# A fill signalled in three parts instead of two, and another order of TensorE's turn, in a two-layer sequence kernel

## The chip, the cores and the metric

The kernel runs on one core of one Trainium2 chip. The metric is the device time of one execution in microseconds (us). The engines are PE (TensorE; PEld is its weight load), DVE (VectorE), ACT (ScalarE), POOL (GpSimd) and SP (SyncE, which here only issues transfers). POOL issues transfers too, on a queue of its own (q0); SP's are on q1. Both are served by the same 16 DMA engines.

## The reference, cut to what matters

Eight sequences of 256 tokens, each token 256 wide, go through two layers. What the change touches lies in layer 0: attention, then a mixture of 64 experts of which each token picks 8.

```python
x = L0_attn_x                                   # (8, 256, 256)
x = x + attn0(layernorm(x))
x = x + moe(layernorm(x))                       # C = 512 places per expert
x = x + attn1(x_normed)
x = x + gated_ffn(layernorm(x))
...
# inside moe, with N = 2048 tokens
scores, idx = top_k(softmax(logits), 8)
pos   = arange(P) - starts[e_sorted]            # place of a token in its expert's list
valid = pos < C
xbuf  = zeros((E, C, D)).at[e_sorted, pos].set(x[tok_sorted], mode='drop')
```

Places in an expert's list go to tokens in their order. So the 256 tokens of the first sequence reach places 0 to 255 of an expert at most, the first 128 tokens of the second sequence places up to 383, and all of the second sequence places up to 511.

## The kernel before

**Stages.** Layer 0 handles the sequences one after the other, in nine turns of a software pipeline written out by hand (`turn(b, ...)` on PE, ACT, DVE and POOL; b from 0 to 8). Then comes a stage over the 64 experts, then layer 1. The expert stage starts when every token's row is in the expert buffer `y_rows` in HBM (64 experts of 512 rows of 1 KB, 33.5 MB).

**The fill.** `y_rows` has to be zero where no token is placed. At the start POOL sets the tile D1 to zero and SP writes it out in 32 transfers of 1 MB (L365). Transfer j clears rows 16j to 16j+15 of every expert, so the first 16 clear places 0 to 255 and the last 16 places 256 to 511. The first 16 count the semaphore `low_rows_cleared` up, the last 16 `high_rows_cleared`. 

**The scatters.** For each sequence POOL issues 16 indirect transfers (L426, `a_scatter`), one for each of two tiles of 128 tokens and each of the 8 picks: 128 rows of 1 KB, whose row numbers come from DVE (`scat`, L1430; semaphore `a_scat`). In POOL's turn b the scatters of sequence b-2 stand beside one small operation, the reciprocal root `rsqrt` (L434) that DVE waits for in the second layer norm of sequence b-1 (`a_norm2`). In turns 2, 6, 7 and 8 three scatters come ahead of `rsqrt`, in turns 3 to 5 none. In turn 2 the first scatter waits for `low_rows_cleared`, in turn 3 the first scatter waits for `high_rows_cleared`; scatters of later sequences come behind these on the same queue. After the ninth turn the 16 scatters of the last sequence follow. `all_sent` waits for all of them; PE, SP and POOL start the expert stage behind it.

**A turn.** In turn b the pipeline holds three sequences. "Ahead" is b+1: PE transposes its normed rows (`a_trans`, L542), ACT and DVE split them in a high and a low part (`a_xT`, `a_xlo` L1308), PE makes queries and keys (L571) and values (L582, L583). "Front" is b: PE makes scores in three groups (`a_scores(b, 0..2)`: L615, L611, L615), DVE multiplies each group by a decay mask (`a_mask`: L1332, L1328, L1332), PE attends (`a_attend(b, 0)` and `(b, 1)`, L630) and ACT copies the result (`a_oT`). "Back" is b-1: PE projects out and adds the residual (`a_out`, L595 to L597), ACT copies it (`a_x1`), DVE takes mean and variance (`a_stats2`, to L1263), POOL the root, DVE scales (`a_norm2`, L1271), PE transposes (`a_back2`, L542) and makes the router's logits (`a_logits`, L644), DVE picks 8 experts (`a_select`, from L1350), PE counts ranks (`a_rank`, L653, L654), DVE works out the places (`a_places`, `a_slots1` to `a_slots3`, L1377 to L1430).

`a_back2` and `a_trans` of the next turn write the same PSUM bank, bank 0; `a_trans(b+1)` therefore waits until `a_places(b-2)` has read it. Values, queries and the projection share bank 2: `a_out(b-1)` waits until ACT has copied the values of b out (`a_vals`), and DVE's and ACT's splits of the next sequence wait until the values have been multiplied.

Of the kernel before, what the change touches and what calls it, by code (L numbers as in the profile page):

```python
# [24 lines left out]
E, TOPK, FE = 64, 8, 96  # L25
# [79 lines left out]
def build(nc, x, consts, ids, w0, b0qk, b0v, w0out, b0out, slopes0, gatew, moe_in, moe_down,  # L105
          slopes1, w1, norm1, identity, out,
          xhat_rows, slot_ids, y_rows):
    with ExitStack() as ctx:
# [163 lines left out]
        a_sel_steps a_ntop a_exp a_selb a_rank_ps a_pos_steps a_slot_steps a_scat zeros_ready low_rows_cleared high_rows_cleared  # L272
# [77 lines left out]
        def _(sp):  # L350
# [10 lines left out]
            pieces = y_rows.rearrange("(e h j n) d -> h j e (n d)", h=2, j=ROW_FILLS // 2, n=n)  # L361
            for h, done in enumerate(("low_rows_cleared", "high_rows_cleared")):
                for j in range(ROW_FILLS // 2):
                    zeros = D1[E * (j % 2):E * (j % 2 + 1)].rearrange("p a b -> p (a b)")
                    sp.dma_start(pieces[h, j], zeros).then_inc(S[done], 16)  # L365
# [65 lines left out]
        def rsqrt(pool, ready, done, v, r, n):  # L431

            pool.wait_ge(S[ready], n)
            pool.tensor_tensor(r, v, half[:, 0:v.shape[-1]], ALU.pow).then_inc(S[done], 1)  # L434

        @block.gpsimd
        def _(pool):
# [7 lines left out]
            def turn(b, back, send):  # L445

                first = 0 if 3 <= b <= 5 else 3
                if send and first:
                    if b == 2:
                        pool.wait_ge(S["low_rows_cleared"], 16 * (ROW_FILLS // 2))  # L450
                    a_scatter(pool, b - 2, range(first))
                if back:
                    rsqrt(pool, "a_var2", "a_rstd2", var2[:], rstd2[:], b)
                if send:
                    if b == 3:
                        pool.wait_ge(S["high_rows_cleared"], 16 * (ROW_FILLS // 2))
                    a_scatter(pool, b - 2, range(first, TB * TOPK))
# [79 lines left out]
        def _(pe):  # L537
# [119 lines left out]
            def turn(b, front, ahead, back):  # L657
# [13 lines left out]
                if front:  # L671
                    a_attend(b, 0)
                    a_scores(b, 2)
                if ahead:
                    a_value(b + 1)
# [5 lines left out]
                if back:  # L681
                    a_rank(b - 1)

# [265 lines left out]
        def _(act):  # L949
# [83 lines left out]
            def turn(b, front, ahead, back):  # L1033
# [4 lines left out]
                if ahead:  # L1038
                    a_query(b + 1)
                    a_keys(b + 1)  # L1040
                    a_vals(b + 1)
# [3 lines left out]
                if front:  # L1045
                    a_oT(b)

# [12 lines left out]
            act.wait_ge(S["high_rows_cleared"], 16 * (ROW_FILLS // 2))  # L1060
# [716 lines left out]
```

## Time and profile before

| | |
|---|---|
| three runs | 1445.44, 1446.8, 1448.21 us; median 1446.8 us |
| the profiled execution | 1444.59 us, of it the span of the core 1442.9 us |
| busy share of the span | PE 90%, PEld 80%, DVE 69%, ACT 55%, POOL 31% |
| layer 0 | until about 264 us of the span |
| mean granted TensorE clock | 0.963 of full speed |

Times are from the span's start. A row of a timeline is: start, duration, engine, line, operation, tiles, shapes, count, and in brackets how long the engine had been idle before it and what it waited for. "issue" means that the profile shows no wait. Rows of the DMA view are: queue, packets, MB moved, and the share of 16 engines' time.

### The profile page before, as it was taken

The page shows a single profiled execution, that of the slowest core. Times are in us where ns is not written, and L with a number is a line of the kernel's source. Part 1 is how long each engine was busy: PE and PEld are TensorE (multiplying, and loading weights), DVE is VectorE, ACT ScalarE, POOL GpSimd, SP SyncE. Part 2 cuts the span into 40 slices and gives each one's busy share as a digit, 9 for nine tenths or more (in the row PEclk, how much of TensorE's full clock was granted, in tenths as well). Part 3 has the DMA queues.
Part 4 walks back from the last instruction along what each step waited for, and adds up shares of the span by engine and source line. Part 5 has one row for each costly group of instructions (what it writes and reads, how often), then busy time and mean ns, then how long its engine had stood idle before and what let it go on. Part 6 is the DMA issues. An engine that isn't in the chain of part 4 may idle for free.

```text
span 1442.9 us, 28718 instructions
## 1 busy us (share of the span) xinstructions
PE 1295.6 (90%) x9260; PEld 1155.5 (80%) x9260; DVE 999.3 (69%) x2071; ACT 797.7 (55%) x1543; POOL 454.1 (31%) x490
## 2 busy tenths in 40 slices
PE   4687870599999999769999999999999999999998
PEld 3465650488888888659999999899899998998997
DVE  5687875277777777656767668677677686776665
ACT  4222212266666666436666666666666666666664
POOL 1046777310011111235226225333252162251110
PEclk9999985799999999979999999999999999999999
DMA  8992232399888989631001001000010010110000
GB/s 305 423 364 95 99 112 96 126 296 304 291 296 295 304 303 301 229 111 35 11 15 53 1 29 39 16 29 22 15 47 4 22 44 2 31 33 1 8 1 9
DMA packets 58383, 173.67 MB, mean 120 GB/s; under 512 B 10064, under 2 KB 26960, under 8 KB 56144
## 3 DMA queue, kind: packets, MB, share of 16 engines
q1 hardware_dynamic: 35952, 103.61, 20.3%
q0 software_dynamic: 21504, 67.13, 14.8%
q10 hardware_dynamic: 864, 2.12, 0.4%
q8 instruction: 37, 0.61, 0.2%
q14 instruction: 26, 0.21, 0.0%
HBM read 86.83 MB, written 85.98 MB: 120 GB/s over the span
## 4 chain that ended last, share of the span: by engine, by line
PE 65%; DVE 12%; DMA 10%; issue 5%; ACT 4%; SPq 2%; POOL 1%; DVEq 0%; ACTq 0%; POOLq 0%
PE bank L795 17%; DMA experts<-in_moe_in 9%; PE bank L800 9%; PE bank L847 6%; PE bank L784 6%; PE bank L830 4%; PE bank L820 4%; PE bank L888 3%; PE bank L714 3%; PE bank L831 2%; PE bank L821 2%; DVE W L1328 1%; DVE experts L1504 1%; DVE experts L1517 1%; ACT experts_r L972 1%
## 5 line engine op out<-in xcount | busy, mean ns | idle before, releaser
L795 PE MATMUL bank<-layer_r 128*128 128x256 f32 x2048 | 308.2, 288 | 9.3 <-issue 4.9
L1308 DVE TENSOR_TENSOR layer_r<-W,layer_r 128x1024 fp32r<-128x1024 f32 (+2 forms) x229 | 256.4, 1120 | 48.0 <-ACT layer_r L1128 48.0
L795 PEld LDWEIGHTS bank<-layer_r 128*128 128x128 f32 x2048 | 266.2, 191 | 14.0 <-issue 12.8
L1128 ACT ACTIVATE layer_r<-W 128x1024 fp32r<-128x1024 f32 (+2 forms) x226 | 221.6, 981 | 60.0 <-PE bank L847 37.4
L526 POOL TENSOR_TENSOR layer<-layer 128x256 f32<-128x256 f32 x120 | 87.3, 727 | 423.3 <-ACT layer L1203 422.8
L714 PE MATMUL bank<-experts_r 128*96 128x512 f32 x768 | 194.9, 403 | 3.7 <-DVE experts_r L1492 3.2
L496 POOL DMA_INDIRECT rows<-y_rows,sidx x128 | 170.5, 1332 | 55.2 <-issue 33.1
L800 PE MATMUL bank<-layer_r 128*128 128x256 f32 x1024 | 175.4, 283 | 0.0
L714 PEld LDWEIGHTS bank<-experts_r 128*96 128x96 f32 x768 | 121.8, 164 | 52.9 <-issue 7.6
L426 POOL DMA_INDIRECT y_rows<-W x128 | 130.4, 1018 | 65.5 <-issue 57.4
L800 PEld LDWEIGHTS bank<-layer_r 128*128 128x128 f32 x1024 | 145.6, 192 | 0.0
L471 POOL DMA_DIRECT2D experts<-y_rows x64 | 34.5, 539 | 291.4 <-PE bank L702 289.3
L1186 ACT ACTIVATE layer<-bank 128x512 f32<-128x512 f32 x128 | 76.5, 598 | 79.4 <-PE bank L800 78.8
L847 PE MATMUL bank<-layer_r 128*128 128x256 f32 x672 | 107.6, 296 | 0.0
L727 PEld LDWEIGHTS bank<-experts_r 96*128 96x128 f32 x768 | 100.3, 189 | 8.6 <-DVE experts_r L1510 1.4
L1486 DVE TENSOR_TENSOR experts_r<-bank,experts_r 128x512 fp32r<-128x512 f32 x128 | 81.8, 679 | 31.1 <-ACT experts_r L1069 31.1
L727 PE MATMUL bank<-experts_r 96*128 96x256 f32 x768 | 102.0, 282 | 1.2 <-DVE experts_r L1510 1.2
L784 PE MATMUL bank<-layer_r 128*128 128x512 f32 x384 | 96.2, 400 | 0.2
L1616 DVE TENSOR_TENSOR layer<-bank,D 128x256 f32<-128x256 f32 x128 | 54.2, 423 | 55.5 <-PE bank L821 55.5
L1308 DVE TENSOR_TENSOR layer_r<-layer,layer_r 128x256 fp32r<-128x256 f32 x176 | 74.4, 423 | 20.0 <-ACT layer_r L972 20.0
L1069 ACT ACTIVATE experts_r<-bank 128x512 fp32r<-128x512 f32 x128 | 68.2, 585 | 35.6 <-PE bank L702 35.6
L1624 DVE SCALAR_TENSOR_TENSOR layer<-layer,bank 128x256 f32<-128x256 f32 x128 | 53.7, 420 | 49.2 <-ACT layer L1203 42.4
(143 smaller groups left out, 2296.7 us busy)
## 6 DMA issues: line engine op xcount, KB each, us to landing
y_rows<-D SPq DMA_DIRECT2D x32, 1024.0 KB, 39.1
experts<-y_rows POOLq DMA_DIRECT2D x64, 512.0 KB, 4.3
y_rows<-experts SPq DMA_DIRECT2D x64, 512.0 KB, 4.4
W<-in_w SPq DMA_DIRECT2D x32, 416.0 KB, 5.2
experts<-in_moe_in SPq DMA_DIRECT2D x64, 192.0 KB, 4.7
experts<-in_moe_down SPq DMA_DIRECT2D x64, 96.0 KB, 4.4
y_rows<-W POOLq DMA_INDIRECT x128, 2.4
rows<-y_rows,sidx POOLq DMA_INDIRECT x128, 3.0
```

Of the source, the lines that this page charges most:

```text
L426: pool.indirect_dma_start(y_rows, bass.IndirectOffsetOnAxis(ap=scat[b % SENDS][:, c:c + 1].bitcast(U32), axis=0), xh2[b % SENDS][:, c // T ...
L496: pool.indirect_dma_start(rows[:, at, :], None, y_rows, bass.IndirectOffsetOnAxis(ap=sidx[:, c:c + 1].bitcast(U32), axis=0), bounds_check= ...
L526: pool.tensor_tensor(ssq, ssq, sq[h % 2], ALU.add).then_inc(S["d_ssq"], 1)
L714: ins = pe.matmul(bank[2 + 2 * s + w][0:FE, :], W[s][:, at:at + FE], x_[s][:, c, :], start=(n == 0), stop=(n == 3 * DC - 1))
L727: ins = pe.matmul(bank[6 + n][:, t * D:(t + 1) * D], h[s][0:FE, q * P:(q + 1) * P], W[s][0:FE, WE:], start=(k == 0), stop=(k == 2))
L784: ins = pe.matmul(bank[1 + n % 6][:, :], x_[:, c, t * P:(t + 1) * P], W[s][:, c * 512:(c + 1) * 512], start=(k == 0), stop=(k == 3 * DC - 1))
L795: pe.matmul(out, Whi1[s][:, c * step + at:c * step + at + P], x_[:, c, :], start=(n == 0 and c == 0 and x_ is hi), stop=False, skip_group_ ...
L800: ins = pe.matmul(out, Wlo1[s][:, c * step + at:c * step + at + P], hi[:, c, :], start=False, stop=(c == DC - 1), skip_group_check=True)
L847: ins = pe.matmul(bank[7][:, t * D:(t + 1) * D], g[h % 2][:, t * P:(t + 1) * P], W[h % 2][:, HW:] if W else out_weights(h), start=(h == 0 ...
L1128: nc.scalar.activation(Whi1[i % 2][:, 0:W.shape[1]], W, ACT.Copy).then_inc(S["d_whi"], 1)
L1308: return nc.vector.tensor_tensor(dst, src, hi.bitcast(F32), ALU.subtract)
L1486: nc.vector.tensor_tensor(xlo[s][:, c, :], bank[c][:, :], xhi[s][:, c, :].bitcast(F32), ALU.subtract).then_inc(S["b_xlo"], 1)
```

## The change

The fill keeps its 32 transfers in the same order; their semaphores become three. The first 16 count `low_rows_cleared` as before, the next 8 `third_rows_cleared`, the last 8 `last_rows_cleared`. On POOL, turn 3 waits for the third quarter, issues three scatters of sequence 1, takes the root of sequence 2, issues the other five scatters of sequence 1's first tile, and only then waits for the last quarter. In turns 4 to 8 the root now comes ahead of all 16 scatters. On PE, the third group of scores moves ahead of `a_attend(b, 0)`, and the values of the next sequence move to the turn's end. ACT copies the values at its turn's end too. No instruction that computes is added or taken away.

```diff
@@ fill, SP
-            pieces = y_rows.rearrange("(e h j n) d -> h j e (n d)", h=2, j=ROW_FILLS // 2, n=n)
-            for h, done in enumerate(("low_rows_cleared", "high_rows_cleared")):
-                for j in range(ROW_FILLS // 2):
-                    zeros = D1[E * (j % 2):E * (j % 2 + 1)].rearrange("p a b -> p (a b)")
-                    sp.dma_start(pieces[h, j], zeros).then_inc(S[done], 16)
+            pieces = y_rows.rearrange("(e j n) d -> j e (n d)", j=ROW_FILLS, n=n)
+            for j in range(ROW_FILLS):
+                zeros = D1[E * (j % 2):E * (j % 2 + 1)].rearrange("p a b -> p (a b)")
+                done = ("low_rows_cleared", "low_rows_cleared", "third_rows_cleared",
+                        "last_rows_cleared")[4 * j // ROW_FILLS]
+                sp.dma_start(pieces[j], zeros).then_inc(S[done], 16)
@@ turn, POOL
-                first = 0 if 3 <= b <= 5 else 3
+                first = 3 if b < 4 else 0
+                if b == 2:
+                    pool.wait_ge(S["low_rows_cleared"], 16 * (ROW_FILLS // 2))
+                if b == 3:
+                    pool.wait_ge(S["third_rows_cleared"], 16 * (ROW_FILLS // 4))
                 if send and first:
-                    if b == 2:
-                        pool.wait_ge(S["low_rows_cleared"], 16 * (ROW_FILLS // 2))
                     a_scatter(pool, b - 2, range(first))
                 if back:
                     rsqrt(pool, "a_var2", "a_rstd2", var2[:], rstd2[:], b)
+                if send and b == 3:
+                    a_scatter(pool, b - 2, range(first, TOPK))
+                    pool.wait_ge(S["last_rows_cleared"], 16 * (ROW_FILLS // 4))
+                    first = TOPK
                 if send:
-                    if b == 3:
-                        pool.wait_ge(S["high_rows_cleared"], 16 * (ROW_FILLS // 2))
                     a_scatter(pool, b - 2, range(first, TB * TOPK))
@@ turn, PE
                 if front:
+                    a_scores(b, 2)
                     a_attend(b, 0)
-                    a_scores(b, 2)
-                if ahead:
-                    a_value(b + 1)
                 if back:
                     a_back2(b - 1)
                     a_logits(b - 1)
...
                 if back:
                     a_rank(b - 1)
+                if ahead:
+                    a_value(b + 1)
@@ turn, ACT
                     a_keys(b + 1)
-                    a_vals(b + 1)
                 if back:
                     a_back2(b - 1)
                     a_exp(b - 1)
                 if front:
                     a_oT(b)
+                if ahead:
+                    a_vals(b + 1)
```

ACT's later wait for the fill, ahead of `decay(1, ...)` behind its ninth turn, becomes two waits for the two new semaphores.

On POOL, in turns 2 to 4, the order before was this (L426 is one scatter, L434 the root; `x13` counts equal rows):

```order
L426 DMA y_rows<-W1 32768x256 [waits low_rows_cleared,a_scat]
L426 DMA y_rows<-W1 32768x256 x2
L434 TENSOR_TENSOR rstd2<-var2,half 128x2 [waits a_var2]
L426 DMA y_rows<-W1 32768x256 x13
L434 TENSOR_TENSOR rstd2<-var2,half 128x2 [waits a_var2]
L426 DMA y_rows<-W1 32768x256 [waits high_rows_cleared,a_scat]
L426 DMA y_rows<-W1 32768x256 x15
L434 TENSOR_TENSOR rstd2<-var2,half 128x2 [waits a_var2]
```

And it is now, in the same turns (L427 is the scatter, L435 the root):

```order
L427 DMA y_rows<-W1 32768x256 [waits low_rows_cleared,a_scat]
L427 DMA y_rows<-W1 32768x256 x2
L435 TENSOR_TENSOR rstd2<-var2,half 128x2 [waits a_var2]
L427 DMA y_rows<-W1 32768x256 x13
L427 DMA y_rows<-W1 32768x256 [waits third_rows_cleared,a_scat]
L427 DMA y_rows<-W1 32768x256 x2
L435 TENSOR_TENSOR rstd2<-var2,half 128x2 [waits a_var2]
L427 DMA y_rows<-W1 32768x256 x5
L427 DMA y_rows<-W1 32768x256 [waits last_rows_cleared]
L427 DMA y_rows<-W1 32768x256 x7
L435 TENSOR_TENSOR rstd2<-var2,half 128x2 [waits a_var2]
```

Eight of the 16 scatters of sequence 1 now stand ahead of the wait for the end of the fill, and the root of sequence 2 stands behind three of them.

On PE, in the middle of turn 1, from the keys of sequence 2 to the logits of sequence 0, the order before was this:

```order
L571 MATMUL bank<-layer_r 128x256 x12
L630 MATMUL bank<-layer,W 32x256 x4
L630 MATMUL bank<-W 32x128 x4
L630 MATMUL bank<-layer,W 32x256 x4
L630 MATMUL bank<-W 32x128 x4
L615 MATMUL bank<-W 128x512 x4
L582 MATMUL bank<-layer_r 128x256 x6
L583 MATMUL bank<-W,ident 128x256
L582 MATMUL bank<-layer_r 128x256 x6
L583 MATMUL bank<-W,ident 128x256
L542 MATMUL bank<-ident,W 128x128 x4
L644 MATMUL bank<-W 128x64 x4
```

And it is now, over the same stretch (L620 are the scores, L635 the attention, L547 the transposes, L649 the logits):

```order
L576 MATMUL bank<-layer_r 128x256 x12
L620 MATMUL bank<-W 128x512 x4
L635 MATMUL bank<-layer,W 32x256 x4
L635 MATMUL bank<-W 32x128 x4
L635 MATMUL bank<-layer,W 32x256 x4
L635 MATMUL bank<-W 32x128 x4
L547 MATMUL bank<-ident,W 128x128 x4
L649 MATMUL bank<-W 128x64 x4
```

The scores stand ahead of the attention, and nothing stands any more between the attention and the transposes of `a_back2`.

The values now stand on PE between the ranks (L658, L659) that end the turn's back part and the transposes (L547) and scores (L620) that begin turn 2:

```order
L658 MATMUL bank<-sel_b,before_b 128x64
L659 MATMUL bank<-seen_b,ones_b 128x64
L658 MATMUL bank<-sel_b,before_b 128x64
L659 MATMUL bank<-seen_b,ones_b 128x64
L587 MATMUL bank<-layer_r 128x256 x6
L588 MATMUL bank<-W,ident 128x256
L587 MATMUL bank<-layer_r 128x256 x6
L588 MATMUL bank<-W,ident 128x256
L547 MATMUL bank<-ident,W 128x128 x4
L620 MATMUL bank<-W 128x512 x4
```

Before, the ranks were followed by the transposes at once.

## Rows read from the trace of the kernel before

**Rows 1.** POOL's timeline, 78 to 134 us, scatters L426 and roots L434:

```profile
78.73 1.19 POOL L426 DMA_INDIRECT y_rows<-W  x1 [20.92 <-issue]
...
98.98 0.97 POOL L426 DMA_INDIRECT y_rows<-W  x1 [0.30 <-issue]
...
112.87 1.04 POOL L426 DMA_INDIRECT y_rows<-W  x1 [6.84 <-DMA y_rows<-D]
...
133.22 0.74 POOL L434 TENSOR_TENSOR rstd<-var,half 128x2 f32<-128x2 f32 x1
```

**Rows 2.** POOL's timeline, from the root after 133.22 to the last scatter:

```profile
155.22 0.74 POOL L434 TENSOR_TENSOR rstd<-var,half 128x2 f32<-128x2 f32 x1
...
263.33 0.97 POOL L426 DMA_INDIRECT y_rows<-W  x1 [0.30 <-issue]
```

**Rows 3.** PE's timeline, its first work of the expert stage:

```profile
265.90 7.01 PE L549 MATMUL bank<-ident 128*128 128x128 f32 x44 [33.34 <-DMA y_rows<-W]
```

**Rows 4.** DMA view, 60 to 78 us: queue, packets, MB, share of 16 engines:

```profile
q1 hardware_dynamic: 580, 7.55, 99.5%
```

**Rows 5.** DMA view, 84 to 102 us:

```profile
q1 hardware_dynamic: 403, 5.24, 78.4%
q0 software_dynamic: 389, 1.09, 21.1%
```

**Rows 6.** DMA view, 79 to 113 us:

```profile
q1 hardware_dynamic: 656, 8.45, 66.5%
q0 software_dynamic: 768, 2.10, 20.5%
```

**Rows 7.** PE's timeline, turn 1, and turn 2 to the end of its projection:

```profile
61.15 0.64 PE L630 MATMUL bank<-layer,W 128*32 128x256 f32 x8 [1.00 <-DVE W L1328]
...
62.59 1.14 PE L615 MATMUL bank<-W 32*128 32x512 f32 x8
63.66 0.98 PE L582 MATMUL bank<-layer_r 128*128 128x256 f32 x6
...
66.05 0.60 PE L542 MATMUL bank<-ident,W 128*128 128x128 f32 x4
67.45 1.10 PE L644 MATMUL bank<-W 128*128 128x64 f32 x8 [0.80 <-ACT W L972]
...
72.33 0.63 PE L542 MATMUL bank<-ident,W 128*128 128x128 f32 x4 [1.34 <-DVE W L1384]
...
77.09 0.59 PE L597 MATMUL bank<-X,ident 128*128 128x256 f32 x2
```

**Rows 8.** DVE's timeline, turn 0, the third mask:

```profile
37.30 2.48 DVE L1332 TENSOR_TENSOR layer<-bank,W 128x512 f32<-128x512 f32 x4 [2.81 <-PE bank L615]
```

**Rows 9.** DVE's timeline, turn 1, from the scaling to the row numbers:

```profile
60.92 0.72 DVE L1271 TENSOR_SCALAR W<-X,mv,rstd 128x256 f32<-128x256 f32 x2
63.74 2.48 DVE L1332 TENSOR_TENSOR layer<-bank,W 128x512 f32<-128x512 f32 x4 [2.10 <-PE bank L615]
...
68.60 0.29 DVE L1350 COPY W<-bank 128x128 f32<-128x128 f32 x1 [1.72 <-PE bank L644]
...
77.49 0.17 DVE L1430 CAST W<-W 128x16 int32<-128x16 f32 x1
```

**Rows 10.** DVE's timeline, sequence 1's row numbers, variances of sequences 1, 2, 3:

```profile
81.75 0.17 DVE L1263 TENSOR_SCALAR var<-mv 128x2 f32<-128x2 f32 x1
...
100.82 0.17 DVE L1430 CAST W<-W 128x16 int32<-128x16 f32 x1
...
105.06 0.17 DVE L1263 TENSOR_SCALAR var<-mv 128x2 f32<-128x2 f32 x1
...
129.42 0.17 DVE L1263 TENSOR_SCALAR var<-mv 128x2 f32<-128x2 f32 x1
```

**Rows 11.** PE's timeline, turn 3, the first group of scores:

```profile
96.56 2.09 PE L615 MATMUL bank<-W 32*128 32x512 f32 x8
```

**Rows 12.** Busy time in a stretch; granted clock is the third number from the end:

```profile
96.00:99.00 3.00, 3.00 (x12) 1.17 (x12) 2.90 (x6) 0.60 (x1) 2.08 (x4) 0.50 1.01 340
```

More of the change, by code:

```diff
@@ L271, in build @@
         a_out_ps a_x1 a_xh2 a_x2T_ps a_x2T a_log_ps a_logit a_ln_steps a_var a_rstd a_ln2_steps a_var2 a_rstd2
-        a_sel_steps a_ntop a_exp a_selb a_rank_ps a_pos_steps a_slot_steps a_scat zeros_ready low_rows_cleared high_rows_cleared
+        a_sel_steps a_ntop a_exp a_selb a_rank_ps a_pos_steps a_slot_steps a_scat zeros_ready low_rows_cleared third_rows_cleared last_rows_cleared
         b_x_ps b_xhi b_xlo b_whi b_wlo b_dhi b_dlo
@@ L1059, in _ @@
                 turn(b, b < NB, b + 1 < NB, b > 0)
-            act.wait_ge(S["high_rows_cleared"], 16 * (ROW_FILLS // 2))
+            act.wait_ge(S["third_rows_cleared"], 16 * (ROW_FILLS // 4))
+            act.wait_ge(S["last_rows_cleared"], 16 * (ROW_FILLS // 4))
             decay(1, D1, "decay1_exp", range(H1))
```

## The prediction

> **What bounds the kernel now.** I began with the chain of work that ended last, saw that up to 264 us it runs through layer 0 and ends there in POOL's scatters, and then read POOL's timeline. The reader is to see three stretches in it. From 78.73 us POOL issues sequence 0's 16 scatters, the last at 98.98; it started when DVE had the row numbers, at 77.66 [rows 1, 9]. From 99.95 to 112.87 it idles but for one root, the last 6.84 us of it for the fill [rows 1]. From 112.87 on it is without a gap until the last scatter at 263.33, 150.5 us [rows 1, 2]. PE's first work of the expert stage had waited 33.34 us for these scatters [rows 3], and SP and POOL wait for them too, so what comes after 264 us moves with the last scatter as one piece. In this last stretch 16 scatters take 20.35 us (112.87 to 133.22), 1.27 us each; a turn with its root takes 22.0 (133.22 to 155.22, the rest being the root and one slow scatter) [rows 1, 2].
>
> So layer 0 ends at: release of the fill's wait, plus the POOL work still undone then.
>
> **The change, part by part.**
>
> *The split of the fill.* Eight of sequence 1's scatters may go before the fill's end. The work left behind the wait falls by 8 x 1.27 = **10.2 us**, if POOL gets those eight issued before the release, and if nothing behind it becomes later than POOL. Its two other waits must not hold. The third quarter: the last eight transfers are 8.39 MB, and from 79 us to the end the fill's queue moved 8.45 MB [rows 6]; so the third quarter is through at about 79 us, before it is asked for. The row numbers of sequence 1: next step.
>
> *PE's order.* In turn 0 the third mask waited 2.81 us for its scores [rows 8]. These now stand ahead of the attention, and DVE's next statistics, which lead through POOL's root to the transposes of turn 1, start 2.8 us earlier. In turn 1 the logits start at 67.45. Between the attention (61.15) and its transposes (66.05) stood the scores, 62.59 to 63.66, 1.07 us, and the values, 63.66 to 66.05, 2.39 us [rows 7]. Both are gone from there: 3.46 us. I take 0.2 off, because the last group of scores must wait for the last piece of the mask before it: 3.3. DVE can use it: its third mask no longer waits 2.10 us [rows 9]. The values go behind the ranks, where PE waited 1.34 us for DVE anyway [rows 7]; the other 1.05 us lie beside the 5.3 us (72.33 to 77.66) in which DVE still works out row numbers [rows 7, 9]. So the first row numbers come 2.8 + 3.3 = 6.1 us earlier, at 71.6; the first scatter at 72.6; sequence 0's last scatter ends at 93.8. Sequence 1's numbers, at 100.99 [rows 10], gain 3.3 once more: 91.6, in time. Three scatters later, at 97.8, POOL wants the variance of sequence 2, which was there at 105.23 [rows 10] and gains the same 9.4: 95.8, in time. The five others are out at about 105, well ahead of the release. The root's place behind three scatters thus costs nothing: it comes some 7 us before its variance was even there until now.
>
> *The release itself.* Scatters that start 6.1 us earlier share the DMA engines with the fill 6.1 us longer. Alone the fill moved 7.55 MB in 18 us, 0.419 MB/us [rows 4]; beside the scatters 5.24 MB in 18 us, 0.291 MB/us, while they moved 1.09 MB, 0.061 MB/us [rows 5]. It loses 0.128 MB/us. Over 6.1 us that is 0.78 MB, made up at 0.291 MB/us: 2.7 us, release at 115.6. The bounds: 0, if the scatters are served no earlier than before though issued earlier; below zero is excluded, since nothing is taken from the engines before the fill's end. The upper bound is that all eight extra scatters are served before it: each carried 2.10/16 = 0.131 MB [rows 6], together 1.05 MB, at 0.128/0.061 = 2.1 MB of fill lost for each: 2.2 MB, at 0.419 MB/us 5.3 us. I take 2.7, because the scatters already on the queue keep it busy until the fill's end in both kernels, so that only the earlier start counts.
>
> In rows 5 the two queues passed 403 and 389 packets, one for one. The Trainium skill says the same (page "DMA: Bandwidth & Descriptors", section "Queues, rings and completion order"): an engine takes turns between its queues, packet by packet. It speaks against a part of this change: whatever brings scatters forward delays the fill that POOL waits for. If each scatter packet cost the fill one packet of full length, 6.1 us would cost 4.1 us, and the sum would be 6.1 us; the rows' 2.7 stand, because the scatters' packets are smaller.
>
> *The turns behind the release.* POOL now sets the pace at 22.0 us a turn, if each root finds its variance ready. From the scaling of one sequence (60.92) to the next variance (81.92) DVE took 21.0 us [rows 9, 10]; 2.10 and 1.72 of it were waits for scores and logits [rows 9], which go. 17.2 remain, 18 with the root. That leaves 4 us of slack in each turn. PE's part of this loop now holds the values' 2.39 us. Counted from the scaling: logits begin at 0.72 + 0.1 + 1.40 = 2.2; ranks end 3.54 us later (67.45 to 70.99, where the 1.34 us began), at 5.8; the values at 8.2; the next transposes, scores and projection take 5.35 us (72.33 to 77.68), to 13.5; ACT's copy of 0.6 us ends at 14.2 [rows 7, 9]. DVE asks for that copy at about 16: row numbers out at 16.7 - 3.8 = 12.9, then a split of 0.6 and a mask of 2.5 [rows 9]. Covered, by 1.8 us there and 4 us at POOL. In turns 6 to 8 the root stands ahead of three scatters that it followed before: 3.8 us earlier for DVE, and free for POOL while the 4 us hold. ACT's later copy of the values lies between the values and the projection, 0.7 us, within the same cover. The two waits on ACT are met long before.
>
> *Sum.* -10.2 + 2.7 = **-7.5 us**. The last scatter starts at 255.8. Against the profiled execution, 1444.59 us, that is 1437.1; this execution lies 2.2 us under the median of the three runs, and against the median it is 1446.8 - 7.5 = **1439.3 us**.
>
> **The rivals.**
>
> *A. The fill is held up to the upper bound.* For it: the queues alternate strictly [rows 5]. Against it: the scatters were queued up to the end before, too. -10.2 + 5.3 = -4.9: 1441.9 us.
>
> *B. The fill is not held up.* For it: beside the fill the scatters get a sixth of the bytes, so that an early start may bring them little. Against it: the fill's own loss in rows 5. -10.2: 1436.6 us.
>
> *C. PE's order doesn't shorten the turns.* Then the root of turn 4 waits for sequence 3's variance, at 129.59 [rows 10], where POOL would want it at 115.6 + 10.2 = 125.8: 3.8 us of the gain go, and as much as 2 more in the next turns. For it: only the waits of rows 8 and 9 speak for shorter turns, and a wait of 0.80 us for ACT stays in each. About 1443.0 to 1445.0 us, most of it no change.
>
> *D. Slower: the values in the loop, on a slow TensorE.* In turn 3 the first scores took 2.09 us at a granted clock of 0.50 (1.2 GHz), where the third scores of turn 1, eight matmuls of the same shape, took 1.14 [rows 7, 11, 12]. PE had just waited for DVE. If POOL's pace leaves PE waiting at each turn, and its clock stays low through the turn, its work in the loop (logits 1.10, attention 1.44, values 2.39, transposes to projection 5.35: 10.3 us) becomes 1.83 times as long, 8.5 us more. The mechanism decides once that growth passes 1.8 + 4 = 5.8 us: beyond it POOL waits for the variance in every turn. At the full 8.5 us it is 2.7 us a turn, over the four turns from root 4 to root 8 11 us: -7.5 + 11 = +3.5, 1450.3 us. Against it: the slow stretch of turn 3 cost little, since the variances lie 23.3 and 24.4 us apart around it [rows 10]; and each wait that PE keeps is near 1 us.
>
> **How the numbers follow.** My forecast (a gain of 6 to 9 us) 57%, A 15%, B 12%, C 10%, D 6%. What a measurement of this kernel tells from no change is about 0.2%, 2.9 us: below 1443.9 is faster, above 1449.7 slower. Forecast, A, B and a fifth of C make 86% faster; the rest of C 8% the same; D 6% slower. The range takes in A and B with the 1.4 us by which the runs lie about their median: 1436.6 - 1.1 = 1435.5 and 1441.9 + 1.6 = 1443.5. C for the most part and D stay outside.
>
> **What would show it.** POOL's first scatter near 72.6 us; eight scatters of sequence 1 out by about 105; then an idle stretch ended by the fill at 115.6 (113 in B, 118 in A); from there no idle before any root, and the last scatter near 255.8. PE's first work of the expert stage 7.5 us earlier, and the distance from there to the end unchanged. DVE's waits of 2.10 and 1.72 us for scores and logits gone in the early turns, and waits for POOL's root in their place later. The forecast is wrong if a root waits for DVE behind the release (C, D), if the release moves by more than 5 us, or if the stretch behind 264 us doesn't keep its length.

## The result, and the profile after

| | before | after |
|---|---|---|
| median (lowest to highest), us | 1446.12 (1445.03 to 1448.21) | 1431.91 (1430.40 to 1434.12) |
| ratio, 95% interval | | 0.9904 (0.9893 to 0.9916) |
| profiled execution, its span, us | 1444.59, 1442.9 | 1432.64, 1430.9 |
| mean granted TensorE clock | 0.963 | 0.964 |

The change is faster, by 14.2 us in this measurement. The forecast had the sign right and the size wrong: 7.5 us were expected, and 1431.91 lies 3.6 us below the range. Four more measurements of the same kernel, below, gave ratios from 0.9916 to 0.9935, on their mean 0.9925, 10.8 us; the mean of all five is 0.9921, 11.4 us.

POOL's timeline after answers to [rows 1, 2]: the first scatter, the roots (L435), the last scatter ahead of the wait and the first behind it, and the last of all.

```profile
75.57 1.19 POOL L427 DMA_INDIRECT y_rows<-W  x1 [18.38 <-issue]
...
79.34 0.76 POOL L435 TENSOR_TENSOR rstd<-var,half 128x2 f32<-128x2 f32 x1
...
101.01 0.75 POOL L435 TENSOR_TENSOR rstd<-var,half 128x2 f32<-128x2 f32 x1
...
107.26 0.98 POOL L427 DMA_INDIRECT y_rows<-W  x1 [0.30 <-issue]
113.65 1.96 POOL L427 DMA_INDIRECT y_rows<-W  x1 [5.41 <-DMA y_rows<-D]
...
124.58 0.74 POOL L435 TENSOR_TENSOR rstd<-var,half 128x2 f32<-128x2 f32 x1
...
145.98 0.76 POOL L435 TENSOR_TENSOR rstd<-var,half 128x2 f32<-128x2 f32 x1
...
210.14 0.76 POOL L435 TENSOR_TENSOR rstd<-var,half 128x2 f32<-128x2 f32 x1
...
252.82 0.98 POOL L427 DMA_INDIRECT y_rows<-W  x1 [0.30 <-issue]
```

The shape is the one that was forecast. Eight scatters of sequence 1 are out by 108.24 us, then POOL idles until the fill ends, and behind that no root waits for DVE. The wait ends 0.8 us later than before (113.65 against 112.87), the last scatter comes 10.5 us earlier (252.82 against 263.33). Root 3, which waited for DVE before, comes without a wait (101.01). From the timeline of before:

```profile
105.31 0.72 POOL L434 TENSOR_TENSOR rstd<-var,half 128x2 f32<-128x2 f32 x1 [5.37 <-DVE var L1263]
```

Behind the release DVE's scaling waits for the root in all five turns, 1.65 to 6.00 us; before it did so in four of five. In DVE's timeline, the variance of sequence 3, which lies ready 3.5 us ahead of its root, and the scaling of sequences 3 and 7:

```profile
120.88 0.17 DVE L1270 TENSOR_SCALAR var<-mv 128x2 f32<-128x2 f32 x1
...
125.36 0.74 DVE L1278 TENSOR_SCALAR W<-X,mv,rstd 128x256 f32<-128x256 f32 x2 [1.65 <-POOL rstd L435]
...
211.01 0.74 DVE L1278 TENSOR_SCALAR W<-X,mv,rstd 128x256 f32<-128x256 f32 x2 [6.00 <-POOL rstd L435]
```

PE's first work of the expert stage, against [rows 3], and the two queues from 79 to 113 us, against [rows 6]:

```profile
255.38 6.84 PE L554 MATMUL bank<-ident 128*128 128x128 f32 x38 [37.21 <-DMA y_rows<-W]
```

```profile
q1 hardware_dynamic: 599, 7.75, 63.0%
q0 software_dynamic: 1054, 2.89, 29.0%
```

The expert stage starts 10.5 us earlier (255.38 against 265.90). In the same 34 us the scatters' queue moved 2.89 MB instead of 2.10.

Turn 1 on PE and on DVE, against [rows 7 and 9]. First PE, from the start of the turn to its logits, the scores L620, the attention L635, the projection L600:

```profile
46.24 1.11 PE L547 MATMUL bank<-ident,W 128*128 128x128 f32 x4 [4.39 <-DVE W L1309]
47.28 2.09 PE L620 MATMUL bank<-W 32*128 32x512 f32 x8
49.31 2.08 PE L600 MATMUL bank<-W 128*128 128x256 f32 x4
...
52.51 1.03 PE L600 MATMUL bank<-W 128*128 128x256 f32 x4
...
56.73 1.17 PE L616 MATMUL bank<-W 32*128 32x256 f32 x16
...
59.45 2.10 PE L620 MATMUL bank<-W 32*128 32x512 f32 x8
61.49 0.64 PE L635 MATMUL bank<-layer,W 128*32 128x256 f32 x8
...
64.27 1.10 PE L649 MATMUL bank<-W 128*128 128x64 f32 x8 [0.69 <-ACT W L977]
```

And the start of the same turn before, to its first projection (L595 is L600 now):

```profile
48.21 1.12 PE L542 MATMUL bank<-ident,W 128*128 128x128 f32 x4 [6.87 <-DVE W L1302]
...
51.28 1.15 PE L595 MATMUL bank<-W 128*128 128x256 f32 x4
```

Then DVE after: the third mask of turn 0 (L1339), the second mask, the scaling, the third mask and the first work on the logits in turn 1, and sequence 0's row numbers.

```profile
35.32 2.48 DVE L1339 TENSOR_TENSOR layer<-bank,W 128x512 f32<-128x512 f32 x4 [0.22 <-PE bank L620]
```

```profile
57.90 2.48 DVE L1335 TENSOR_TENSOR W<-bank,W 128x512 f32<-128x512 f32 x4 [1.48 <-PE bank L616]
60.30 0.73 DVE L1278 TENSOR_SCALAR W<-X,mv,rstd 128x256 f32<-128x256 f32 x2
60.94 2.48 DVE L1339 TENSOR_TENSOR layer<-bank,W 128x512 f32<-128x512 f32 x4
...
65.42 0.29 DVE L1357 COPY W<-bank 128x128 f32<-128x128 f32 x1 [1.35 <-PE bank L649]
...
74.32 0.18 DVE L1437 CAST W<-W 128x16 int32<-128x16 f32 x1
```

The third masks wait no longer (2.81 and 2.10 us before, 0.22 and none now), but DVE's wait for the logits shrank from 1.72 to 1.35 us only, and the scaling comes 0.62 us earlier, not 2.8 [rows 9].

### The profile page after: what moved, and what is told of

The parts are those of the page before. It is cut to its first block, busy times and chain, and to the rows that moved or that the text cites. A ratio compares the mean times of both kernels' runs of the same rounds, so it can differ in the third digit from the quotient of the medians.

```text
span 1430.9 us, 28719 instructions
## 1 busy us (share of the span) xinstructions
PE 1298.4 (91%) x9260; PEld 1156.8 (81%) x9260; DVE 999.2 (70%) x2071; ACT 799.4 (56%) x1543; POOL 453.8 (32%) x490
## 4 chain that ended last, share of the span: by engine, by line
PE 66%; DMA 9%; issue 8%; POOL 6%; DVE 6%; ACT 3%; SPq 1%; another core or an unknown queue 0%; POOLq 0%; DVEq 0%; ACTq 0%
PE bank L800 17%; PE bank L805 9%; DMA experts<-in_moe_in 7%; PE bank L852 7%; PE bank L789 6%; POOL y_rows L427 5%; PE bank L719 4%; PE bank L835 4%; PE bank L825 4%; PE bank L893 3%; PE bank L826 2%; PE bank L836 2%; PE bank L732 2%; PE bank L707 1%; PE bank L576 1%
## 5 line engine op out<-in xcount | busy, mean ns | idle before, releaser
L427 POOL DMA_INDIRECT y_rows<-W x128 | 129.9, 1015 | 61.4 <-issue 55.6
```

What stands on the lines that cost most here:

```text
L427: pool.indirect_dma_start(y_rows, bass.IndirectOffsetOnAxis(ap=scat[b % SENDS][:, c:c + 1].bitcast(U32), axis=0), xh2[b % SENDS][:, c // T ...
```

## Experiments

The table has the traces of all runs. "Wait ended" is the start of the first scatter behind the wait for the fill's end, where POOL had idled for it (the idle time in brackets); "rest" is the span less the start of PE's expert stage.

| run | first scatter | wait ended | last scatter | PE's expert stage | span | rest |
|---|---|---|---|---|---|---|
| before | 78.73 | 112.87 (6.84) | 263.33 | 265.90 | 1442.9 | 1177.0 |
| before_again | 79.34 | 111.88 (4.34) | 263.89 | 266.46 | 1444.1 | 1177.6 |
| after | 75.57 | 113.65 (5.41) | 252.82 | 255.38 | 1430.9 | 1175.5 |
| after_again | 73.87 | 114.97 (8.51) | 253.31 | 255.88 | 1434.9 | 1179.0 |
| after_third | 74.45 | 115.29 (8.23) | 253.84 | 256.40 | 1432.2 | 1175.8 |
| after_fourth | 75.00 | 113.68 (6.08) | 252.09 | 254.66 | 1430.5 | 1175.8 |
| after_fifth | 73.92 | 115.76 (9.23) | 253.75 | 256.31 | 1435.0 | 1178.7 |
| split_alone | 79.24 | no wait | 265.75 | 268.32 | 1444.2 | 1175.9 |
| split_three | 79.91 | no wait | 264.87 | 267.43 | 1443.4 | 1176.0 |
| order_alone | 74.55 | 112.05 (12.30) | 260.66 | 263.23 | 1437.6 | 1174.4 |
| late_start | 83.42 | no wait | 256.34 | 258.90 | 1436.7 | 1177.8 |
| dve_shift | 74.98 | 114.14 (5.85) | 253.71 | 256.27 | 1433.8 | 1177.5 |
| root_first | 78.39 | 111.58 (1.13) | 249.49 | 252.05 | 1425.6 | 1173.5 |
| root_first_again | 78.56 | 113.95 (3.32) | 251.93 | 254.49 | 1429.9 | 1175.4 |

**Is the gain in layer 0?** Both kernels are measured once more, unchanged. One theory puts the whole gain in layer 0, the other a part of it in the stages behind.

> The changed kernel once more. Theory 'layer 0': the change gains what POOL's last scatter moved, 10.5 us (263.33 to 252.82); the 1.5 us by which the stretch behind it was shorter (1179.6 against 1178.1 us) is scatter between executions. Then the timed gain lies between 9 and 12 us, and the stretch from the last scatter to the end is within 1177 to 1181 us here too. Rival 'later stages': the change also shortens what comes behind layer 0, and the gain is 13 to 15 us, with the stretch near 1178 us again while the kernel before keeps 1179.6.

> The kernel before once more, for a second trace. Theory 'layer 0': last scatter at 263.3 within 1 us, the stretch behind it scatters by 1 to 2 us around 1179.6. Rival 'later stages': the stretch is again 1179.6 within 0.5 us.

Measured: 1435.6 us against 1444.41, ratio 0.9935 (0.9919 to 0.9950); before_again took 1445.78. The five traces of after start the expert stage at 254.66 to 256.40, mean 255.73; the two of before at 265.90 and 266.46. That is 10.4 us in layer 0. The rest is 1177.0 us on the mean of after's five and 1177.3 in before's two, and it lies between 1173.5 and 1179.0 over all runs, in no order that follows the kernels. So 10.4 us of the gain are layer 0's. What the first measurement showed beyond them lies behind layer 0, where nothing was changed, and the four other measurements (10.8 us on their mean) do not repeat it. A difference of 1 us there cannot be told from nothing with two traces of before.

**Each part alone.** split_alone has the new fill and POOL's new order, but PE and ACT as before; order_alone the reverse. The edit of split_alone, on the changed kernel (ACT's copy of the values moves back with them):

```diff
                 if front:
-                    a_scores(b, 2)
                     a_attend(b, 0)
+                    a_scores(b, 2)
+                if ahead:
+                    a_value(b + 1)
...
-                if ahead:
-                    a_value(b + 1)
```

The edit of order_alone is the other half: fill and POOL as before (shown in part: POOL's lines that come back; the three signals and the waits for them go).

```diff
-                first = 3 if b < 4 else 0
+                first = 0 if 3 <= b <= 5 else 3
...
                 if send:
+                    if b == 3:
+                        pool.wait_ge(S["high_rows_cleared"], 16 * (ROW_FILLS // 2))
                     a_scatter(pool, b - 2, range(first, TB * TOPK))
```

> The fill's three signals and POOL's order as in the changed kernel, PE's and ACT's order as before. Theory 'both are needed': the eight scatters get out ahead of the release (near 113 us), but then the root of turn 4 waits for the variance of sequence 3 at about 129.6 where POOL wants it at about 123, and the turns of 23.3 to 24.4 us stay longer than POOL's; the last scatter comes at 260 to 262 us, a gain of 1 to 4 us. Rival 'the split is the gain': the last scatter at 253 us, a gain of 10 us.

> PE's and ACT's order as in the changed kernel, the fill's two signals and POOL's order as before. Theory 'both are needed': the first scatter comes at about 75.6 us, but POOL then idles until the fill's end at 113 to 114 us and has 16 + 96 scatters left, 150 us: last scatter at 263 us, a gain of -1 to 2 us. Rival 'shorter turns are the gain': each turn that POOL waited in starts earlier, a gain of 3 us or more.

Measured: split_alone 1446.48 us, ratio 1.0013 (1.0004 to 1.0021), a little slower than before, where a gain of 1 to 4 us had been expected; order_alone 1442.18, 0.9989 (0.9979 to 0.9999), with the last scatter at 260.66 and not at 263. Neither part is worth much by itself, and together they give 0.992. POOL's timeline of split_alone shows what took the place of the wait for the fill, at roots 4 to 7:

```profile
130.13 0.72 POOL L435 TENSOR_TENSOR rstd<-var,half 128x2 f32<-128x2 f32 x1 [6.65 <-DVE var L1269]
...
154.37 0.72 POOL L435 TENSOR_TENSOR rstd<-var,half 128x2 f32<-128x2 f32 x1 [2.91 <-DVE var L1269]
...
177.67 0.72 POOL L435 TENSOR_TENSOR rstd<-var,half 128x2 f32<-128x2 f32 x1 [1.66 <-DVE var L1269]
...
201.36 0.72 POOL L435 TENSOR_TENSOR rstd<-var,half 128x2 f32<-128x2 f32 x1 [2.33 <-DVE var L1269]
```

The variances still come when they came before (129.88 here, 129.42 in [rows 10]), so POOL, which is through with its work earlier, waits 13.6 us for them in four turns; that is more than the 10.2 us gained at the fill. In order_alone the variances are early, and POOL stands before the fill's end instead:

```profile
99.02 0.72 POOL L434 TENSOR_TENSOR rstd<-var,half 128x2 f32<-128x2 f32 x1 [2.94 <-DVE var L1264]
...
112.05 1.32 POOL L426 DMA_INDIRECT y_rows<-W  x1 [12.30 <-DMA y_rows<-D]
```

**Is it POOL's later order that makes split_alone slow?** split_three is split_alone with three scatters ahead of the root again in turns 6 to 8, as before.

```diff
-                first = 3 if b < 4 else 0
+                first = 0 if 4 <= b <= 5 else 3
```

> The split alone (PE's and ACT's order as before), and in turns 6 to 8 three scatters ahead of the root again, as in the kernel before. Theory 'the loop on DVE and PE sets the turns without the new PE order': the root of turn 4 again waits 6 to 7 us for its variance, to about 130; but in turns 6 to 8 POOL has scatters to issue while it would wait, and the last scatter comes at 260 to 263, 3 to 5 us earlier than the 265.75 of the split alone. Rival 'POOL's order in turns 6 to 8 costs nothing': 265 to 266.5.

Measured: 1445.1 us in one run, last scatter at 264.87 where 260 to 263 were expected and split_alone had 265.75. Root 4 waits 6.65 us as it did, and with the three scatters ahead POOL waits for row numbers in two later turns (0.90 and 1.94 us of idle time). One trace, and 0.9 us less than split_alone's: the order of the later turns is not what makes split_alone slow. What it shows besides is DVE's old pace, at which POOL waits for variances or row numbers.

**What delays the fill?** late_start is the changed kernel with a wait for the third quarter ahead of all scatters and root 2 ahead of it, so that sequence 0's scatters start late but all else stays; after_third stands beside it on the same chip.

```diff
-                first = 3 if b < 4 else 0
+                first = 3 if b == 3 else 0
                 if b == 2:
+                    rsqrt(pool, "a_var2", "a_rstd2", var2[:], rstd2[:], b)
+                    pool.wait_ge(S["third_rows_cleared"], 16 * (ROW_FILLS // 4))
...
-                if back:
+                if back and b != 2:
```

> The changed kernel, but in turn 2 POOL takes the root first and then waits for the third quarter of the fill too, so that the first scatter comes at about 80.5 us and not at 74 to 75.6. Theory 'scatters that are served ahead of the fill's end delay it': the release, which came at 113.7 and 115.0 us in the changed kernel's traces, comes at 111.5 to 113.0; POOL has its 24 scatters out by about 112.6 and waits for 1 us or less; the last scatter comes 1 to 2 us earlier than in the changed kernel, at 251 to 252.3. Rival 'the early start is part of the gain': POOL is late at the release, and the last scatter comes 1 us or more later, at 254 or behind it.

> The changed kernel a third time, beside the runs below. Theory 'layer 0': PE's first work of the expert stage at 255.4 to 255.9 us as in its two other traces, the stretch behind it anywhere from 1174 to 1179 us, and the timed gain between 9 and 12 us. Rival 'later stages': a gain of 13 to 15 us as in the first measurement.

Measured: late_start 1438.51 us, 0.9960 (0.9945 to 0.9976); after_third 1434.15, 0.9930 (0.9912 to 0.9947), its expert stage at 256.40 and so 0.5 us later than expected. POOL's timeline of late_start:

```profile
83.42 1.19 POOL L427 DMA_INDIRECT y_rows<-W  x1 [4.09 <-issue]
...
108.26 0.75 POOL L435 TENSOR_TENSOR rstd<-var,half 128x2 f32<-128x2 f32 x1
109.20 1.17 POOL L427 DMA_INDIRECT y_rows<-W  x1 [0.19 <-issue]
110.68 0.98 POOL L427 DMA_INDIRECT y_rows<-W  x1 [0.31 <-DMA y_rows<-D]
...
127.44 0.72 POOL L435 TENSOR_TENSOR rstd<-var,half 128x2 f32<-128x2 f32 x1 [1.66 <-DVE var L1272]
```

The profile names the fill beside the scatter of 110.68. That scatter does not wait for it (the wait stands ahead of the one of 115.80); the row says only that the fill has just landed. The last count of the fill's semaphore stands at 110.58 us in this trace, and at 112.85 to 114.95 in the five of after, so that the fill ends 2.3 to 4.4 us earlier here, and POOL never idles for it. Yet the last scatter comes 2.5 us later than in after_third, where a gain of 1 to 2 us had been expected: the rival came, because POOL still issued sequence 0's scatters when root 3 was due. From that root (108.26) to the next, which DVE ended, it is 19.2 us: one turn of DVE's loop with PE's new order.

All traces can now be set side by side by the fill's last count. With 16 scatters ahead of the wait it stands at 111.95 and 110.95 (before) and, with a start 4.5 us earlier, at 111.12 (order_alone), so that the earlier start alone delays nothing in that trace. With 24 and an early start it stands at 112.85 to 114.95 (after) and 113.34 (dve_shift). With 24 and a late start it stands at 110.21 to 111.08 in four traces (split_alone, split_three, late_start, root_first), but at 113.14 in root_first_again. The delay thus came in all six traces with both, and in one of five with the eight scatters more alone. In that one it hung on a single piece: 127 of the last quarter's 128 counts were in by 108.91 us, the last one at 113.14. What decides that was not taken further. The fill's own progress counts as well: from 20 to 60 us, ahead of all scatters, its queue moved 15.88 MB in after and 14.94 in after_fifth, 0.94 MB, which by the 0.419 MB/us of [rows 4] is 2.2 us (an estimate); their releases lie 2.1 us apart.

**Why is the stretch behind the release shorter than the sum?** In after it is 138.5 us from the wait's end to the last scatter (mean of five), in before 150.5 and 152.0; eight scatters are 10.2 us of it, so 1.8 to 3.3 us more are gone. Some scatters last 1.2 to 1.97 us instead of 0.97, and all of these begin while DVE is in one of its wide operations with two inputs. POOL and DVE of before, and then the pair of after at the wait's end:

```profile
144.58 1.68 POOL L426 DMA_INDIRECT y_rows<-W  x1 [0.30 <-issue]
```

```profile
144.19 1.23 DVE L1400 TENSOR_TENSOR W<-W 128x1024 f32<-128x1024 f32 x1
```

```profile
113.54 1.22 DVE L1416 TENSOR_TENSOR W<-W 128x1024 f32<-128x1024 f32 x1
```

The scatter of 144.58 ends at 146.26, 2.07 us after the operation's start; that of 113.65 lasts 1.96 us and ends at 115.61, again 2.07 us after it. The three other slow ones of before (169.02, 192.03 and 215.33) end 2.07 or 2.08 us after the start of L1400 as well. The theory: what a run loses depends on the phase between POOL's scatters and DVE's wide operations. dve_shift moves that phase in the changed kernel: three copies that nobody reads, in DVE's chain ahead of L1407 (shown in part; two counts of steps grow with them).

```diff
+                for _ in range(3):
+                    st.done(nc.vector.tensor_copy(left, logit))
+                    st.settled()
```

> The changed kernel with three small copies on DVE (128x128, nobody reads them) ahead of the wide comparison in each turn, some 0.9 us, while DVE waits 1.7 to 6 us for POOL's root in each turn behind the release. Theory 'a scatter that begins while a wide DVE operation with two inputs runs ends 2.07 us after that operation's start': the operations now begin 0.2 to 0.4 us ahead of a scatter in turns 4, 6, 7 and 8, each of which costs 0.6 to 0.9 us; the distance from the release to the last scatter grows from 138.3 to 139.2 us to 141 or 142. Rival 'DVE has slack, so nothing changes': the distance stays within 138 to 139.5.

Measured: 1435.52 us in one run, last scatter 139.6 us behind the wait's end, where the theory had 141 to 142 and the rival 138 to 139.5. The amount missed, and lies near the rival's: the copies moved the operation by 0.9 to 2.6 us, 1.6 on the mean, instead of 0.9, into other phases. What speaks for the theory is that the rule held at every hit of this run, for instance here, POOL and then DVE (its L1410 is L1407 of after):

```profile
156.99 1.39 POOL L427 DMA_INDIRECT y_rows<-W  x1 [0.30 <-issue]
```

```profile
156.30 1.23 DVE L1410 TENSOR_TENSOR W<-W 128x1024 f32<-128x1024 f32 x1
```

158.38 is 2.08 us after 156.30. Over the runs in which POOL waited for the fill, the stretch is 137.6 us plus the time lost in slow scatters (those above 1.2 us, less 0.97 each; three near the end, of 1.54, 1.97 and 1.30 us, stand in every run and are not counted):

| run | lost in slow scatters, us | stretch, us | stretch less loss, us |
|---|---|---|---|
| after | 1.43 | 139.17 | 137.7 |
| after_again | 0.81 | 138.34 | 137.5 |
| after_third | 0.95 | 138.55 | 137.6 |
| after_fourth | 0.80 | 138.41 | 137.6 |
| after_fifth | 0.44 | 137.99 | 137.6 |
| dve_shift | 2.09 | 139.57 | 137.5 |
| root_first | 0.30 | 137.91 | 137.6 |
| root_first_again | 0.44 | 137.98 | 137.5 |
| order_alone (eight scatters more) | 0.80 | 148.61 | 147.8 |
| before (eight scatters more) | 2.71 | 150.46 | 147.8 |

before_again lost 1.66 us and needed 152.01, 2.5 us more than its loss explains; most of that are two waits for row numbers in its turns 7 and 8 (2.2 us beyond the usual 0.30 each):

```profile
198.71 0.97 POOL L426 DMA_INDIRECT y_rows<-W  x1 [0.90 <-DVE W L1430]
...
221.57 0.97 POOL L426 DMA_INDIRECT y_rows<-W  x1 [1.94 <-DVE W L1430]
```

The Trainium skill names such a contention (page "GPSIMD Engine Reference", section "8. Key points"): GpSimd shares its SBUF interfaces with VectorE and contends with VectorE instructions that have two SBUF inputs. The traces agree, and those that were kept hold the contrast. Over all 14, 45 scatters begin in such a 128x1024 operation 0.15 us or more before its end: 44 end 0.84 or 0.85 us behind that end, and one 0.92 us (order_alone, 112.05). Of 301 that begin in a mask, one of whose two inputs comes from a PSUM bank, none lasts over 1.04 us, but for three of 1.19 us that are the first scatters of their traces, as long there as in every trace. And one scatter begins in the wide operation with one input, the reduction that follows; it takes its usual time. DVE and POOL of root_first_again:

```profile
113.47 1.22 DVE L1415 TENSOR_REDUCE W<-W 128x16 f32<-128x1024 f32 x1
```

```profile
113.95 0.97 POOL L427 DMA_INDIRECT y_rows<-W  x1 [3.32 <-DMA y_rows<-D]
```

So it is two inputs out of SBUF that hold a scatter up, and not width alone, though for the reduction one case is all there is. That the shared interfaces are the reason is not shown; no run tells them from another reason.

**A better order?** If DVE has time to spare and an early start delays the fill, the root can come ahead of the scatters in turns 2 and 3 too. root_first does that.

```diff
-                first = 3 if b < 4 else 0
+                first = 0
+                if back:
+                    rsqrt(pool, "a_var2", "a_rstd2", var2[:], rstd2[:], b)
                 if b == 2:
                     pool.wait_ge(S["low_rows_cleared"], 16 * (ROW_FILLS // 2))
                 if b == 3:
                     pool.wait_ge(S["third_rows_cleared"], 16 * (ROW_FILLS // 4))
-                if send and first:
-                    a_scatter(pool, b - 2, range(first))
-                if back:
-                    rsqrt(pool, "a_var2", "a_rstd2", var2[:], rstd2[:], b)
-                if send and b == 3:
-                    a_scatter(pool, b - 2, range(first, TOPK))
+                    a_scatter(pool, b - 2, range(TOPK))
                     pool.wait_ge(S["last_rows_cleared"], 16 * (ROW_FILLS // 4))
```

> The changed kernel with one more difference: in turns 2 and 3, too, POOL takes the root ahead of the sequence's first scatters, not behind three of them (turn 3: root, wait for the third quarter, eight scatters, wait for the end of the fill, eight scatters). Theory 'scatters served before the fill's end set the release': the first scatter comes only behind root 2, near 79.7 us instead of 73.9 to 75.6, sequence 0's scatters end near 100 us, root 3 follows at about 100 us without having to wait behind anything, the eight early scatters of sequence 1 are out by 111.5 us, and since fewer scatters are served before the fill's end it is released at 111.5 to 113, without any or with under 1 us of idle time ahead of it (113.65 to 115.29 us and 5.4 to 8.5 us of idle in the changed kernel). Then 137.7 us and the slow scatters: last scatter at 250 to 252 (252.8 to 253.8 in the changed kernel), no root waits for DVE; 1 to 3 us less in layer 0. Rival 'late start costs as much as it brings', as it did in the run that started at 83.42 us: sequence 1's early scatters are not done when the fill ends, or DVE's variances come later and roots wait for them: last scatter at 253.5 to 256.5, no gain or a loss of up to 3 us against the changed kernel.

> The changed kernel as it is, for the comparison on the same chip: last scatter at 252.8 to 253.9 us, release at 113.6 to 115.3, ratio to before 0.992 to 0.995 by the theory that layer 0 alone gains (10.5 us, less what the later stages scatter). Rival: the first measurement of 0.9904 was the true one, and the ratio comes out at 0.991 or below.

Measured: root_first 1430.44 us, 0.9908 (0.9893 to 0.9923); after_fourth 1432.28, 0.9920 (0.9907 to 0.9934). POOL's timeline of root_first:

```profile
78.39 1.19 POOL L427 DMA_INDIRECT y_rows<-W  x1 [0.34 <-issue]
...
99.31 0.75 POOL L435 TENSOR_TENSOR rstd<-var,half 128x2 f32<-128x2 f32 x1
...
111.58 1.27 POOL L427 DMA_INDIRECT y_rows<-W  x1 [1.13 <-DMA y_rows<-D]
...
249.49 0.97 POOL L427 DMA_INDIRECT y_rows<-W  x1 [0.30 <-issue]
```

The wait for the fill is nearly gone, and the last scatter comes 2.6 us earlier than in after_fourth. The fourth trace of after has its last scatter 0.7 us earlier than expected (252.09). Since the intervals overlap, both were measured again.

> The kernel of root_first as it is, measured once more beside the changed kernel, since the intervals of the first comparison overlap (0.9908 and 0.992). If its 2.6 us in layer 0 (last scatter 249.49 us, after_fourth 252.09) are its own, the last scatter starts at 249 to 252 again, release at 111 to 113 with under 2 us of idle time, and the ratio to before lies 0.001 to 0.002 below that of after_fifth. If they were a matter of that execution (its fill had moved less by 60 us than after_fourth's), last scatter at 252 or later and equal ratios.

> The changed kernel as it is, beside root_first_again: last scatter at 252 to 254 us, release at 113.6 to 115.3, ratio 0.9915 to 0.9935.

Measured: 1434.0 us, 0.9927 (0.9913 to 0.9942) against 1434.13, 0.9916 (0.9901 to 0.9932). In the traces layer 0 is 1.8 us shorter again, but the ratio isn't lower, against what was expected, and POOL waits for the fill again (3.32 us, until 113.95, where under 2 us and 111 to 113 had been expected; after_fifth's 115.76 lies 0.5 us above its own range). So root_first's layer 0 is some 2 us shorter in both pairs of traces, and the whole time doesn't tell it from the changed kernel.

## Why the prediction was wrong in size

**What bounds, and the rule for the end of layer 0.** Right. POOL's release plus its undone work is the end in every run in which POOL waited for the fill, and all behind it moved as one piece, within the few microseconds by which it varies.

**The split, -10.2.** Right: 10.2 us lie between the 147.8 and 137.6 of the table. It was called free if nothing behind became later than POOL; split_alone shows that this condition, not the split, needs PE's order. The third quarter was through at 83.54 us and not at 79, still well ahead of the scatter that asks for it at about 97.5.

**The first scatter, 6.1 us earlier.** Mis-sized: 3.2 us in the profiled execution, 3.2 to 5.5 over all pairs of traces. Two things were left out. The scores ahead of the attention took 2.10 us (59.45), as they wait piece by piece for the mask ahead of them, where 0.2 us had been put down for that. And of the 2.0 us that turn 0 did give (its mask came at 35.32 and not at 37.30, where 2.8 had been put down, and PE began turn 1 at 46.24 and not at 48.21) only 0.62 were left at DVE's scaling. PE had waited 4.39 us and ran at a granted clock of 0.50 (1.2 GHz) from 46 to 52 us, so that its first projection of four matmuls took 2.08 us, and the same four 1.03 at 52.51. Before, that projection began at 51.28, its clock was 0.50 from 48 to 51 and 0.83 in the microsecond behind, and it took 1.15 us. In after_again and after_fifth the granted clock was back at full (2.4 GHz) at 49.34 and 49.44 us, in the other three traces of after between 50.98 and 52.12, and those two have the earliest first scatters, 73.87 and 73.92. The smaller gain cost nothing, since all eight early scatters were out 5.4 us ahead of the release.

**The release, +2.7.** On the mean of five traces it is +2.3 (114.67 against the 112.38 of two), between the bounds and near the value taken; the profiled execution shows +0.8. The reason given for it fell: order_alone starts as early and pays nothing, so it is not the earlier start alone that counts, and the rate of rows 5 times 6.1 us came near by chance. The scatters really started 4.5 us earlier on the means, for which the rows' rate gives 2.0 us and one full packet for each scatter packet 3.0, in place of 4.1; +2.3 does not decide between them.

**The turns behind the release, 22.0 us.** This is the step that failed. 22.0 was read from one turn of before, slow scatter included, and 150.5 us were carried over less 10.2, with nothing put down for a change in what these turns lose. Root to root the turns of after take 21.4, 21.7, 21.3 and 21.2 us. The stretch behind the release shrank by 12.7 us on the means (138.5 against 151.2), 2.5 more than the eight scatters. Of these, 1.3 are slow scatters (0.9 us lost on the mean of five, 2.2 on that of two), and most of the rest are the waits for row numbers in before_again. So -10.2 + 2.3 - 2.5 = -10.4, layer 0's measured gain. As far as one trace shows, it goes with PE's order and not with the split: order_alone's stretch, 148.6, is shorter than before's by much the same, 2.6. That the scatters collide less is in part luck of the phase: dve_shift, the changed kernel in another phase, lost 2.1 us to them. The slack of 4 us was about right: in after the variances lie ready 3.5 to 5.1 us ahead of their roots behind the release, over all five traces 2.3 to 6.3. For a whole turn of DVE, 18 us in the prediction, late_start shows 19.2.

**The rest of the miss.** Layer 0's 10.4 us alone would have given 1446.8 - 10.4 = 1436.4 us, inside the range and at rival B's place, though not for B's reason, since the fill was held up. Between 10.4 and the 14.2 us of the first measurement lie 3.8 us from behind layer 0, which nothing in the change explains and the later measurements do not repeat. The range had 1.1 us below rival B for such scatter, taken from three runs of one kernel, while that stretch varied by 5.5 us over the traces.

**The rivals.** A and B bound the release only, and neither came: +5.3 and 0 against +2.3. C's condition was made by split_alone: the first wait was seen (6.65 us, after 3.8 in the working), but the next three turns were priced at 2 us and cost 6.9. As a whole it gave 1.0013 and not a small gain. D did not come: POOL waited for no variance behind the release. PE's low clock did cost something, but in turn 1, where before had it too (0.55 from 46 to 52 us).

## What to carry to other kernels

When a wait is shortened on an engine that another engine's loop feeds, price both: here one half of the change alone was 0.13% slower, the other 0.11% faster, and both together 0.8% faster. A turn's time read from one trace contains collisions that depend on the phase of two engines; take the bare cost of the instructions and list the collisions as a term of their own. And the range needs the scatter of the stages that don't change, which two or three runs of one kernel don't show.

## What the runs showed of the hardware

A scatter that POOL begins during a DVE operation with two wide inputs out of SBUF ends 0.84 to 0.85 us behind that operation's end (44 of the 45 that begin 0.15 us or more ahead of it, over 14 traces), which for an operation of 1.23 us is 2.07 to 2.08 us behind its start, so that an issue of 0.97 us becomes up to 1.97 us long. Masks, with one of two inputs from PSUM (301 scatters), and the one-input reduction of 1.22 us (one scatter) did not do this.

The end of a fill of many transfers can hang on one piece. In root_first_again 127 of the last 128 counts had come by 108.91 us, the last one came at 113.14, and POOL's wait ended at 113.95. With 24 scatters issued early the last count came at 112.85 to 114.95 in all six traces, with 16 at 110.95 to 111.95, early start or not; with 24 issued late it came by 111.08 in four traces of five.
